# Block 1's q stored and loaded by itself, and k for positions 0 to 255 in groups of four heads

**Trace summary.** The page is one execution under the profiler, slowest core; times in us unless marked ns, Lnnn a source line. Parts: engine busy times, 40 slices in busy tenths (PEclk is TensorE's granted clock), DMA queues, the critical chain, the costliest instruction groups (busy, mean ns, idle before and its releaser), DMA issues.

```text
span 201.0 us, 5447 instructions; the slowest of 8 cores (197.0 to 201.0 us)
## 1 busy us (share of the span) xinstructions
PE 168.0 (84%) x1400; PEld 131.8 (66%) x1400; DVE 160.0 (80%) x448; ACT 133.7 (66%) x444; POOL 101.1 (50%) x197
## 2 busy tenths in 40 slices
PE   6786596379399799899899799889779999999980
PEld 2243254147168578768668568578669998999970
DVE  2467889948877987889989998889996678887762
ACT  4177879938747556899998796998898523333210
POOL 6325003833684567584888888838886013042101
PEclk9999969958856969999999999999999999999996
DMA  4846224999994000000000000000000000000000
GB/s 107 266 130 159 81 71 113 175 259 140 150 257 86 0 5 0 3 3 0 3 3 3 0 0 18 3 0 3 0 0 3 3 3 0 3 2 13 5 13 13
DMA packets 14602, 10.55 MB, mean 52 GB/s; under 512 B 1068, under 2 KB 14444, under 8 KB 14572
## 3 DMA queue, kind: packets, MB, share of 16 engines
q1 hardware_dynamic: 14156, 10.07, 21.8%
q10 hardware_dynamic: 416, 0.14, 0.3%
HBM read 8.76 MB, written 1.44 MB: 51 GB/s over the span
## 4 chain that ended last, share of the span: by engine, by line
PE 53%; issue 11%; DVE 11%; SPq 9%; ACT 6%; DMA 5%; POOL 2%; DVEq 0%; POOLq 0%; ACTq 0%
PE H L1023 14%; PE S L1023 6%; PE S L935 5%; PE XB L1043 5%; PE YB L1091 5%; PE OB L1069 5%; SPq L410 4%; SPq L405 4%; PE OB L1091 4%; DVE nm L713 3%; DMA k_stack<-k_parts 3%; ACT ex L565 3%; PE S L1091 3%; DMA xin<-x 2%; PE S L961 2%
## 5 line engine op out<-in xcount | busy, mean ns | idle before, releaser
L565 ACT ACTIVATE ex<-S,nm 128x128 f32<-128x128 f32 (+3 forms) x128 | 67.2, 544 | 14.3 <-DVE nm L713 13.9
L713 DVE TENSOR_REDUCE nm<-S 128x1 f32<-128x384 f32 (+3 forms) x88 | 54.6, 633 | 9.5 <-PE S L961 9.3
L935 PE MATMUL S<-k_stack,q_stack 72*128 72x256 bf16 (+2 forms) x96 | 30.1, 349 | 13.2 <-ACT ex L565 8.2
L506 POOL TENSOR_TENSOR rz<-Z,minus_one 128x1 f32<-128x1 f32 x48 | 27.3, 570 | 26.4 <-DVE ex L837 15.2
L1023 PE MATMUL H<-n2T,w1s 128*128 128x128 f32 x160 | 27.4, 296 | 2.9 <-DVE gact L858 2.5
L1043 PE MATMUL XB<-ident,ex 128*128 128x128 f32 x148 | 26.5, 298 | 2.6 <-ACT xT L596 2.5
L565 ACT ACTIVATION_READ_ACCUMULATOR ex<-S,nm 128x1 f32 x128 | 28.4, 222 | 0.0
L837 DVE SCALAR_TENSOR_TENSOR ex<-ex,negc 128x128 f32<-128x128 f32 (+3 forms) x50 | 26.5, 545 | 1.3 <-POOL negc L507 0.7
L596 ACT COPY xT<-XB 128x512 f32<-128x512 f32 (+2 forms) x45 | 23.8, 529 | 5.0 <-PE XB L1043 5.0
L1023 PEld LDWEIGHTS H<-n2T,w1s 128*128 128x128 f32 x160 | 22.3, 202 | 6.1 <-issue 4.3
L581 ACT ACTIVATE th<-H 128x256 f32<-128x256 f32 x40 | 15.8, 396 | 15.6 <-PE H L1023 14.4
(11 more groups left out here) (151 smaller groups left out, 281.6 us busy)
## 6 DMA issues: line engine op xcount, KB each, us to landing
k_stack<-k_parts SPq DMA_DIRECT2D x18, 96.0 KB
w1s<-w SPq DMA_DIRECT2D x1, 1408.0 KB, 8.9
w3s<-w SPq DMA_DIRECT2D x1, 1408.0 KB, 8.3
w2s<-w_full SPq DMA_DIRECT2D x1, 1024.0 KB, 8.6
q_stack<-q_parts SPq DMA_DIRECT2D x9, 96.0 KB
k_parts<-parts SPq DMA_DIRECT2D x6, 128.0 KB, 2.3
k_stack<-k_parts SPq DMA_DIRECT2D x12, 48.0 KB
q_parts<-parts SPq DMA_DIRECT2D x3, 128.0 KB, 2.3
```

The lines of the kernel that those rows point to most:

```text
L506: then_wait(gp.tensor_tensor(rz[:, i:i + 1], Z[:, zb, 1, h:h + 1], minus_one[:, :], ALU.pow))
L565: ins = nc.scalar.activation(ex[:, u % EXR, m, 0:N], S[f % RING][:, c * N:(c + 1) * N], ACT.Exp, bias=nm[:, u % NMR, m:m + 1], scale=1.0, ...
L713: v.tensor_reduce(dst, src, AX.X, ALU.max, negate=True).then_inc(nm_ready, 1)
L935: mm(sbank[:, c * N:(c + 1) * N], stacks[0][:, h, j * P:(j + 1) * P], stacks[1 + m][:, h, 0:N], start=(c == 0), stop=False, skip_group_che ...
```

**Timings so far.**

- time, median of 3: 201.42 us (201.38 to 202.43)
- profiled execution: its own time: 202.61 us
- its span on the slowest core (core 6): 201.0 us
- spans of the eight cores: 197.0 to 201.0 us
- busy share: PE, DVE, ACT, POOL: 84%, 80%, 66%, 50%
- DMA queue of SyncE (q1): 14156 packets, 10.07 MB
- stack loads of k / of q: 30 issues / 15 issues
- load of w3: size, issue to landing: 1408 KB, 8.3 us
- first expert matmul of block 0 (line 1023): at 59.58 us
- longest waits of PE for stack loads, core 0: 1.31 us, ending at 39.57; 3.51 us, ending at 53.43
- TensorE's granted clock in the span's 40 slices: 9 or more in 27 of them

**Computes.**

```python
def attention(x, Wq, Wk1, Wk2, Wv, Wo, lambda_logit):   # T = 512, 16 heads, head size 8
    q, k1, k2, v = (split_heads(x @ W.T) for W in (Wq, Wk1, Wk2, Wv))
    s1 = einsum('bhqd,bhkd->bhqk', q, k1) * SCALE
    s2 = einsum('bhqd,bhkd->bhqk', q, k2) * SCALE
    # causal mask, softmax of each
    attn = softmax(s1) - sigmoid(lambda_logit) * softmax(s2)
    attn = attn / max(sum(abs(attn)), 1e-6)
    return (attn @ v) @ Wo.T

x = x + layernorm(attention(layernorm(x)))
x = x + layernorm(experts(layernorm(x)))     # top 2 of 8 experts, 352 hidden, and a shared expert
```

**Change tried.** q's scratch tensor becomes two: block 1's positions (128 to 255) and those of blocks 2 and 3 (256 to 511); block 0's q is no longer stored. The first is stored with k's parts, and loaded in one DMA of 72 rows of 4 KB each (each part row read three times by a broadcast). k for positions 0 to 255 is loaded in four groups of four heads, two stacks of three pieces each. Behind them come the three stores of the later q, k's group of heads 0 to 7 for positions 256 to 511, a wait for the stores, the later q in one DMA (72 rows of 8 KB), w3, and k's last group. TensorE waits for k groups at heads 0, 4, 8 and 12 of block 1, and for q at head 0 of block 1 and of block 2.

```diff
-    q_scratch = nc.dram_tensor("q_parts", (PARTS, HD, H, T), BF16, kind="Internal").ap()
+    q_scratch = [nc.dram_tensor(n, (PARTS, HD, H, w), BF16, kind="Internal").ap()
+                 for n, w in (("q_second", P), ("q_later", T - 2 * P))]
...
-    LOADS = ((0, G, 0, HALF), (G, 2 * G, 0, HALF), (2 * G, H, 0, HALF), (0, 2 * G, HALF, T), (2 * G, H, HALF, T))
-    LOAD_COUNT = 16 * 3 * PARTS
+    LOADS = tuple((lo, lo + G, 0, HALF) for lo in range(0, H, G)) + ((0, 2 * G, HALF, T), (2 * G, H, HALF, T))
+    LOAD_COUNT = 16 * 2 * PARTS
...
-        stacks = [sb(n, [KR, H, T], BF16) for n in ("q_stack", "k1_stack", "k2_stack")]
+        q_stacks = [sb("q_stack0", [KR, H, P], BF16), sb("q_stack1", [KR, H, T - 2 * P], BF16)]
+        k_stacks = [sb(n, [KR, H, T], BF16) for n in ("k1_stack", "k2_stack")]
...
             def store(m, i):
-                to = q_scratch[i] if m == 0 else k_scratch[m - 1, :, i]
-                sp.dma_start(to.rearrange("d h t -> h d t"), parts[:, m, i, :]).then_inc(parts_stored[m], 16)
-
-            def load_q(g, lo, hi, p0, p1):
-                rows = q_scratch[:, :, lo:hi, p0:p1].rearrange("i d h t -> (i d) h t")
-                for i in range(PARTS):
-                    sp.dma_start(stacks[0][i:KR:PARTS, lo:hi, p0:p1], rows).then_inc(stack_loaded[g], 16)
+                to, p0, p1 = (q_scratch[0][i], P, 2 * P) if m == 0 else (k_scratch[m - 1, :, i], 0, T)
+                sp.dma_start(to.rearrange("d h t -> h d t"), parts[:, m, i, p0:p1]).then_inc(parts_stored[m], 16)
+
+            def load_q(later):
+                rows = q_scratch[later].rearrange("i d h t -> (i d) (h t)")
+                sp.dma_start(q_stacks[later][:, :, :].rearrange("r h t -> r (h t)"),
+                             rows.unsqueeze(1).broadcast_to([PARTS * HD, PARTS, rows.shape[1]])
+                             ).then_inc(q_loaded[later], 16)
...
+            sp.wait_ge(parts_stored[0], PARTS * 16)
+            load_q(0)
             for g, part in enumerate(LOADS):
-                for m in range(3):
+                if g == H // G:
+                    for i in range(PARTS):
+                        sp.dma_start(q_scratch[1][i].rearrange("d h t -> h d t"), parts[:, 0, i, 2 * P:T]
+                                     ).then_inc(later_stored, 16)
+                for m in (1, 2):
                     if g == 0:
                         sp.wait_ge(parts_stored[m], PARTS * 16)
-                    if m == 0:
-                        load_q(g, *part)
-                    else:
-                        load_k(m, g, *part)
-                if g == W3_AFTER:
+                    load_k(m, g, *part)
+                if g == H // G:
+                    sp.wait_ge(later_stored, PARTS * 16)
+                    load_q(1)
                     load_up(w3, sw3, w3s)
...
+                    if t0 in (H, 2 * H) and fill_of[t0, 0] == f:
+                        pe.wait_ge(q_loaded[t0 // H - 1], 16)
...
-                            mm(sbank[:, c * N:(c + 1) * N], stacks[0][:, h, j * P:(j + 1) * P],
-                               stacks[1 + m][:, h, 0:N], start=(c == 0), stop=False, skip_group_check=True)
+                            q = q_stacks[0][:, h, :] if j == 1 else q_stacks[1][:, h, (j - 2) * P:(j - 1) * P]
+                            mm(sbank[:, c * N:(c + 1) * N], q, k_stacks[m][:, h, 0:N], start=(c == 0), stop=False, skip_group_check=True)
```

More of the change, by code:

```diff
@@ L148, in build @@
     NO_DOWN = [NO_DOWN_FIRST] * (NJ - 2) + [(0, 1, 2, 3, 4, 6, 7, 8)] * 2
-    VPAD_TICK, W3_AFTER = 1, 2
+    VPAD_TICK = 1
     def tail(tick, offsets):
@@ L333, in build @@
         parts_stored = [sem(f"parts_stored{m}") for m in range(3)]
+        later_stored, q_loaded = sem("later_stored"), [sem(f"q_loaded{n}") for n in range(2)]
         stack_loaded = [sem(f"stack_loaded{g}") for g in range(len(LOADS))]
@@ L409, in load_k @@
                 for i in range(PARTS):
-                    sp.dma_start(stacks[m][PARTS * HD * i:PARTS * HD * (i + 1), lo:hi, p0:p1], rows
+                    sp.dma_start(k_stacks[m - 1][PARTS * HD * i:PARTS * HD * (i + 1), lo:hi, p0:p1], rows
                                  ).then_inc(stack_loaded[g], 16)
```

**Predicted.** Bound where the change acts by SyncE's chain of issues and the landing behind it; waits of 2.6 + 1.07 = 3.7 us, taken as 3.6, so 201.42 - 3.6 = 197.8 us, 8 in 10 between 196.0 and 200.2.

**Effect.** The edit saved 0.58% of the run time.

The changed kernel is a little faster: the ratio to the kernel before is 0.9942 (95% interval 0.9918 to 0.9966), with medians of 201.57 and 202.54 us over 20 executions each. By that ratio the gain is 1.2 us, of the 3.6 that were forecast. Taken over all eight cores instead of the slowest one, the mean span went from 198.63 us to 197.72 us, 0.91 us less. Ratios and mean spans leave out the executions in which some cores ran slow (for the mean spans 12 of a later launch remain of the kernel before, and 13 of the changed one), and as the profiled execution of the changed kernel, of 203.11 us, is one of those, it serves for steps between instructions and not for its span.

A forecast was written before the change was run, and what follows sets the result against it.

The forecast's parts named there:

- both waits: TensorE's waits at head 8 of block 1 and at block 2's first head; both should go, 2.6 + 1.07 = 3.7 us.
- the first wait: TensorE's 3.37 us wait for heads 8 to 15 of block 1, claimed to delay the work by 2.6 us.
- the second wait: TensorE's 1.07 us wait at block 2's first head, claimed to delay the work by at most 1.07 us.
- VectorE's tail: VectorE's work on block 0's tail at block 2's start, which could take part of the second gain; no separate size.
- block 1's single q load may land too late: Strongest way to slower: block 1 starts at about 33 instead of 28.78 us, total about 203 us; chance of slower 0.06.
- The level it started from: The time of the kernel before, 201.42 us, from which the forecast subtracted its gain of 3.6 us.
- a little more may return through the clock: After the first wait the clock was granted at 0.50, so a little more gain might return; no size given.

**Why the prediction was wrong.**

- **That both waits would go: right.** No core of the changed kernel waited for a load in its scores. Block 1's k was issued by 30.2 us (forecast 31) and w3 at 35.8 (forecast 37), and the experts did not wait for it. What freed SyncE is the one q load: 0.93 us, where nine q pieces had taken 2.95 + 2.39 + 2.38 = 7.7 us. The Trainium skill (Perfetto Trace Analysis, DMA Optimizations) advises batching small transfers into larger ones; by the time that SyncE spends on the issues the trace agrees.
- **That the first wait, TensorE's for k of heads 8 to 15 at head 8 of block 1, delays the work by 2.6 us: the step that failed.** It took TensorE's delay for the delay of the kernel. TensorE makes scores into a ring of three banks and runs ahead of VectorE, which takes their row maxima. On five of eight cores of the kernel before, TensorE came to head 8 0.5 to 1.0 us late and VectorE not at all: its step from head 7 to head 8 was 1.08 to 1.10 us, as without the wait. On average VectorE lost 0.53 us there. The core that the forecast was read from, the slowest of one execution, lost 1.9 us; it was one of two with a long first wait.
- **That the second wait, at block 2's first head, gives at most 1.07 us more: right as a bound of the average, but sized from the same core.** Core 6 had a short one, and others one of up to 4.16 us. VectorE lost 0.42 us on average, and 1.55 at most (core 1). Block 0's tail stands among its row maxima, so that it is late at this place with or without the wait: on core 5 of the changed kernel it starts on block 2's scores 3.6 us after TensorE began them. On core 6 itself VectorE lost nothing (4.25 us from head 15 to block 2's head 1, with the wait as without). The forecast named VectorE's tail as something that might take a part of this second gain; it took all of it on that core and 1.66 of the 2.08 us on average.
- **That block 1's single q load may land too late: it did not.** TensorE began block 1 at 28.6 us on average of eight cores, 28.3 before, and not at 33.
- **The level it started from.** 201.42 us was the median of three executions; over 20 it is 202.54. So 1.1 us of the 3.8 between the forecast time and the measured one lies in the start, and the rest in the gain.
- **That a little more may return through the clock: not shown.** The mean granted clock was 0.945 before and 0.946 after. In the profiled executions VectorE's heads 8 to 15 of block 1 took 0.39 us less than before, and heads 1 to 8 of block 2 took 0.65 us more, both by less than single cores of one execution differ there. A low stretch behind the start of block 2 is there with the waits and without them, and ahead of it TensorE now stands idle for ScalarE instead (0.95 and 1.93 us on core 6).
- **The main cause of the measured outcome:** the waits that were removed were mostly hidden behind a VectorE that ran late by itself. Of the 3.4 us by which they delayed TensorE on average, 0.53 + 0.42 = 0.95 us reached VectorE, and the mean span fell by 0.91 us. That the two agree so well is in part luck: the 0.95 comes from one execution of each kernel, and behind the two places VectorE took 0.39 us less and 0.65 us more than before. The experiments bear out the hiding from both sides. With the load of w3 put ahead of block 2's loads, one core had a wait of 2.27 us at block 2 again; VectorE's step there, from head 15 to block 2's head 1, stayed at 4.26 us, and the kernel with such waits on three of its cores kept the gain (ratio 0.9941, interval 0.9903 to 0.998, against 0.9942). With w2 put ahead as well, that core waited 6.86 us, VectorE's step was 8.28 us, TensorE's plus 0.93, and the kernel took 1.8% more than the one before. That the clock ate the gain was ruled out by holding the granted clock up in both kernels with extra matmuls on zeros: each got 1.1 to 1.2 us faster in mean span, and the gap between them was 1.08 us where it had been 0.91. In that pair 0.40 us of the gap lay in VectorE's two steps and more outside them: 0.57 us of it in heads 8 to 15, which took 13.1 to 13.3 us at a granted clock of 0.87 behind a long first wait and 11.64 us at 0.98 or more elsewhere. So what reaches VectorE isn't the whole price of a wait.
- **Mean and slowest core.** The time is that of the slowest of eight cores, and the landing of loads differs from core to core. The slowest core's mean span fell by 1.27 us and the eight cores' mean by 0.91, so that removing an uneven wait may have been worth a little more in the time than in the mean; the difference between the two isn't clear of the scatter.

The Trainium skill (Perfetto Trace Analysis, Optimization Strategies) says to speed up the engines that block the critical path when the matmul engine is idle waiting on others. Here the trace adds a qualification: TensorE's idle time before loads was 1.77 + 3.38 us on core 5 alone, and removing such waits on all cores saved 0.91 us in mean span, since VectorE was behind.

**What to carry to other kernels.**

An engine that runs ahead of a slower one through a ring of buffers may wait for free. Before pricing a wait, look at the next engine: whether it stood idle in its turn (here the row maximum, 1.10 us from head to head across a wait of 1.77 us), and how late it is already. Where it isn't late enough, add what the clock costs behind the wait. And price a wait on all cores, not on the one that ended last in one execution.

**What the runs showed of the hardware.**

- The granted clock can be kept up cheaply. With one to three extra matmuls on zeros in each tick of block 1 and the two ticks ahead of it, it was 0.93 instead of 0.50 from 55 to 60 us on core 6. VectorE's time from block 2's head 1 to head 8 fell from 20.37 to 18.41 us and from head 8 to 15 of block 1 from 12.43 to 11.64 (means of eight cores), while its step from head 15 to block 2's head 1 rose from 4.25 to 5.09, probably by the added work; the mean span fell by 1.24 us. The Trainium skill (TensorE: Matmul & The Clock Gate, Loop structure matters more than you think) warns of long DMA waits that leave the matmuls behind them at the lower clock. The changed kernel shows the same fall (0.50 from 55 to 60 us on core 6) without any DMA wait, after gaps of 0.95 and 1.93 us for ScalarE.
- The landing of one and the same load differs between cores of one execution: with w3 and w2 ahead of it, the later q let block 2 start 4.81 us after head 15 on core 4 and 10.91 us after it on core 7.
- SyncE's issues behind a large load take longer; that the load is the reason is likely, but no run varied it alone. On core 5 of the changed kernel the 24 k pieces of 48 KB took 13.77 us (0.57 each), and the six of 96 KB behind w3 (1408 KB) took 7.38 us (1.23 each), where the six ahead of w3 took 3.05 (0.51 each).
